# Score columns of the far rows on ScalarE, and beta2 moved from X to the residual copy

## The edit

In layers 0 and 1, X is only multiplied by g2; beta2 is left out of it. The rows of the softmax sum to one, so the aggregate lacks exactly one beta2, and the residual another. VectorE doubles beta2 of the first two layers once, and GpSimd writes X + 2 beta2 into h. In half A this comes right after the product; in half B it comes in the next layer, behind the masks and around the first variances. The sums then add to h and not to X. The last layer keeps its two operations on X. The far half's score columns, three small operations, go from VectorE to ScalarE, between its second norms of half B, and the exponential of tile 2 now follows the last of these norms.

```diff
--- before.py
+++ after.py
@@ -84,6 +84,7 @@
         ffn_col = sb("ffn_col", [P, 3, KD])
         out_col = sb("out_col", [P, HALVES + 1, KD])
         attn_bias = sb("attn_bias", [P, L])
+        attn_bias8 = sb("attn_bias8", [P, L])
         k_dot = sb("k_dot", [P, L, 2])
         neg_sum = sb("neg_sum", [P, L, 2])
         s_raw = sb("s_raw", [P, NT, 2])
@@ -216,6 +217,8 @@
         ff_moved = sem("ff_moved")
         z_ready = sem("z_ready")
         x_ready = sem("x_ready")
+        betas_doubled = sem("betas_doubled")
+        residual_ready = sem("residual_ready")
         n1_ready = sem("n1_ready")
         front_ready = sem("front_ready")
         front_done = sem("front_done")
@@ -350,9 +353,21 @@
                 l, half = divmod(u, HALVES)
                 t = half * UR + r
                 pool.wait_ge(z_ready, u * UR + r + 1)
-                step(pool.tensor_tensor(X[:, t, 0:D], h[:, t], row_s[:, l, 2], ALU.mult))
-                pool.tensor_tensor(X[:, t, 0:D], X[:, t, 0:D], row_s[:, l, 3] if l < L - 1 else x_in[:, t], ALU.add)\
-                    .then_inc(x_ready, 1)
+                ins = pool.tensor_tensor(X[:, t, 0:D], h[:, t], row_s[:, l, 2], ALU.mult)
+                if l < L - 1:
+                    ins.then_inc(x_ready, 1)
+                else:
+                    step(ins)
+                    pool.tensor_tensor(X[:, t, 0:D], X[:, t, 0:D], x_in[:, t], ALU.add).then_inc(x_ready, 1)
+
+            def residual(u, r):
+
+                l, half = divmod(u, HALVES)
+                t = half * UR + r
+                pool.wait_ge(x_ready, u * UR + r + 1)
+                if u == r == 0:
+                    pool.wait_ge(betas_doubled, 1)
+                pool.tensor_tensor(h[:, t], X[:, t, 0:D], row_s[:, l, 3], ALU.add).then_inc(residual_ready, 1)
 
             pool.memset(neg_half[:], -0.5).then_inc(norm_consts, 1)
             pool.memset(eps_row[:], EPS).then_inc(norm_consts, 1)
@@ -378,8 +393,14 @@
                         own_edge(UR + 3)
                 for t in range(NT):
                     mask(B, t)
+                if l:
+                    residual(A - 1, 0)
+                    residual(A - 1, 1)
                 for r in range(UR):
                     power(0, r, r + 1, A * UR + r + 1)
+                if l:
+                    residual(A - 1, 2)
+                    residual(A - 1, 3)
                 for r in range(UR):
                     power(0, UR + r, UR + r + 1, B * UR + r + 1)
                     if l == L - 1 and r % 2:
@@ -412,6 +433,8 @@
                                 power(1, t0 + r, t0 + r + 1, u * UR + r + 1)
                             if r:
                                 affine(u, r - 1)
+                                if l < L - 1:
+                                    residual(u, r - 1)
                             if l == L - 1 and r == UR - 1:
                                 power(2, 0, 1, 1)
                         if l == L - 1:
@@ -560,7 +583,10 @@
                     done[r] = step(dve.reciprocal(rden[:, tile[r]:tile[r] + 1], sums[r][:, D:D + 1]))
                 for r in rows:
                     need(done[r])
-                    dve.scalar_tensor_tensor(h[:, tile[r]], sums[r][:, 0:D], rden[:, tile[r]:tile[r] + 1], X[:, tile[r], 0:D],
+                    if l:
+                        dve.wait_ge(residual_ready, (l - 1) * NT + tile[r] + 1)
+                    dve.scalar_tensor_tensor(h[:, tile[r]], sums[r][:, 0:D], rden[:, tile[r]:tile[r] + 1],
+                                             h[:, tile[r]] if l else X[:, tile[r], 0:D],
                                              ALU.mult, ALU.add).then_inc(agg_moved, 1)
                 for r in rows:
                     dve.wait_ge(agg_moved, u * UR + r + 1)
@@ -686,6 +712,8 @@
                     for i in range(1, L):
                         for w in range(2):
                             step(dve.tensor_tensor(attn_row[:, i, w], attn_row[:, i, w], row_s[:, i - 1, 2], ALU.mult))
+                    dve.tensor_tensor(row_s[:, 0:L - 1, 3], row_s[:, 0:L - 1, 3], row_s[:, 0:L - 1, 3], ALU.add)\
+                        .then_inc(betas_doubled, 1)
                 if part == 2:
                     need(steps[0])
                     step(dve.tensor_reduce(neg_sum[:, 1:L], attn_row[:, 1:L], mybir.AxisListType.X, ALU.add))
@@ -693,6 +721,7 @@
                     need(steps[0])
                     step(dve.tensor_tensor(attn_bias[:, 1:L], attn_bias[:, 1:L], k_dot[:, 1:L, 1], ALU.add))
                     need(step(dve.tensor_scalar(neg_sum[:, 1:L], neg_sum[:, 1:L], -1.0, None, ALU.mult)))
+                    need(step(dve.tensor_scalar(attn_bias8[:, 1:L], attn_bias[:, 1:L], 1.0 - SLOPE, None, ALU.mult)))
 
             def start_dots(w, a, b):
                 for t in range(a, b):
@@ -853,7 +882,6 @@
                         second_shift(B, r)
                 if l + 1 < L:
                     second_shift(B, UR - 1)
-                    columns(l + 1, 1)
             front_first(1, 0)
             second_shift(GNN - 1, UR - 1)
             front_stats(1, 1)
@@ -917,6 +945,14 @@
 
                     act.wait_ge(t_ready, u * NT + UR)
                 act.activation(H_row[:, u % HALVES], h_bank[:, 0:U], ACT.Copy).then_inc(h_copied, 1)
+
+            def far_columns(l):
+
+                act.wait_ge(s_ready, (l + 1) * NT)
+                act.activation(s8[:, UR:NT], s_ij[:, UR:NT, 1], ACT.Copy, scale=1.0 - SLOPE)
+                act.activation(s2[:, UR:NT], s_ij[:, UR:NT, 1], ACT.Copy, scale=SLOPE)
+                act.activation(c8[:, UR:NT], s_ij[:, UR:NT, 0], ACT.Identity, scale=1.0 - SLOPE, bias=attn_bias8[:, l:l + 1])\
+                    .then_inc(cols_ready, 1)
 
             def copy_near_h(l):
                 act.wait_ge(near_h_bcast, l)
@@ -1087,9 +1123,12 @@
                     copy_near_h(l + 1)
                     copy_s(l + 1, 0)
                     for r in range(UR):
+                        if r == UR - 1:
+                            far_columns(l + 1)
                         second_norm(B, r)
-                        if r < UR - 1:
+                        if r < UR - 2:
                             exps(HALVES * (l + 1), r)
+                    exps(HALVES * (l + 1), UR - 2)
                 else:
                     for r in range(UR):
                         front_second(0, r)
```

## What the kernel has to compute

```python
# GNN, L = 3 layers, mask = adj + I > 0
for l in range(L):
    si, sj = x @ attn_w[l, :d], x @ attn_w[l, d:]
    scores = si[:, :, None] + sj[:, None, :] + attn_b[l]
    scores = where(scores >= 0, scores, 0.2 * scores)
    attn = softmax(where(mask, scores, -inf), axis=-1)
    agg = einsum('bij,bjd->bid', attn, x)
    h = layernorm(x + agg, g1[l], beta1[l])
    ff = gelu(h @ W1[l] + b1[l]) @ W2[l] + b2[l]
    x = layernorm(h + ff, g2[l], beta2[l])
# around it: x + GNN(layernorm(x)), then x + FFN(layernorm(x)) with experts
```

## Where the time went without the edit

| | before |
|---|---|
| profiled execution | 367.94 us |
| span of the slowest core (core 0) | 366.1 us |
| spans of all cores | 359.4 to 366.1 us |
| TensorE matmul busy | 317.9 us (87%) |
| VectorE busy | 280.6 us (77%) |
| ScalarE busy | 215.1 us (59%) |
| GpSimd busy | 202.5 us (55%) |
| GpSimd g2 product L353 (24 tiles) | 17.4 us, 727 ns each |
| mean granted TensorE clock, core 0 | 0.971 |
| granted clock, core 0, 122 to 126 us, 126 to 130 us | 0.67, 0.50 |

### Its profile

One profiled execution on the slowest core, in us unless ns is written; L12 is line 12 of the kernel. 1 busy time (PEld: TensorE's weight loads), 2 busy tenths in 40 slices (PEclk: granted clock), 3 DMA queues, 4 the chain that ended last, 5 costly groups with the idle time before them and its releaser, 6 DMA issues. The chain is left out here.

```text
span 366.1 us, 5315 instructions; the slowest of 8 cores (359.4 to 366.1 us)
## 1 busy us (share of the span) xinstructions
PE 317.9 (87%) x1778; PEld 219.6 (60%) x1778; DVE 280.6 (77%) x764; ACT 215.1 (59%) x346; POOL 202.5 (55%) x303
## 2 busy tenths in 40 slices
PE   2468999889799689999979967999896999999996
PEld 0456867448358467855835845785482586354485
DVE  5989798696979988879697999886947847946521
ACT  2692578784473347679546435767925653854742
POOL 2499353498506756739860676677998644700000
PEclk9999999999989789999998989999999899999999
DMA  6999300330110000013211000300340000000101
GB/s 179 263 278 317 108 0 4 115 115 2 57 60 0 0 2 1 0 59 94 81 57 58 2 0 0 115 2 0 88 143 2 1 2 2 0 2 0 57 2 57
DMA packets 11437, 21.28 MB, mean 58 GB/s; under 512 B 1425, under 2 KB 8081, under 8 KB 11282
## 3 DMA queue, kind: packets, MB, share of 16 engines
q1 hardware_dynamic: 11120, 20.88, 18.7%
q10 hardware_dynamic: 290, 0.07, 0.2%
HBM read 19.89 MB, written 1.05 MB: 57 GB/s over the span
## 5 line engine op out<-in xcount | busy, mean ns | idle before, releaser
L1193 PE MATMUL agg<-X,prob 128*128 128x257 f32 x288 | 75.7, 418 | 6.4 <-ACT prob L937 6.3
L1193 PEld LDWEIGHTS agg<-X,prob 128*128 128x128 f32 x288 | 58.8, 211 | 18.2 <-ACT prob L937 9.4
L1257 PE MATMUL ff<-w2s,prob 128*128 128x256 f16 x576 | 64.9, 273 | 0.6 <-DVE prob L585 0.6
L336 POOL TENSOR_TENSOR prob<-prob,nbr_t 128x512 f32<-128x512 f32 x40 | 48.5, 1233 | 24.6 <-DVE prob L533 24.6
L1257 PEld LDWEIGHTS ff<-w2s,prob 128*128 128x128 f16 x576 | 56.1, 98 | 8.3 <-DVE prob L585 1.2
L1233 PE MATMUL work<-inT,w1s 128*128 128x512 f16 x192 | 50.1, 402 | 9.7 <-DVE prob L585 7.6
L892 ACT ACTIVATE h<-h,shift,rstd 128x256 f32<-128x256 f32 x48 | 27.8, 596 | 42.3 <-DVE shift L462 41.9
L937 ACT ACTIVATE prob<-prob,s 128x512 f32<-128x512 f32 x48 | 33.7, 717 | 26.2 <-POOL prob L336 24.7
L319 POOL TENSOR_TENSOR var_e<-mv,eps_row 128x1 f32<-128x1 f32 (+1 forms) x66 | 15.0, 228 | 58.2 <-DVE mv L570 21.2
L1233 PE MATMUL agg<-inT,w1s 128*128 128x512 f16 x192 | 45.4, 386 | 0.5 <-DVE prob L585 0.5
L320 POOL TENSOR_TENSOR rstd<-var_e,neg_half 128x1 f32<-128x1 f32 (+1 forms) x66 | 38.2, 579 | 5.2
(11 more groups left out here) (139 smaller groups left out, 572.5 us busy)
## 6 DMA issues: line engine op xcount, KB each, us to landing
chunk<-in_w SPq DMA_DIRECT2D x20, 512.0 KB, 4.2
prob<-in_adj SPq DMA_DIRECT2D x8, 512.0 KB, 14.3
row_s<-in_rows SPq DMA_DIRECT2D x1, 1536.0 KB, 25.7
h<-in_x SPq DMA_DIRECT2D x2, 512.0 KB, 4.8
nbr<-in_x SPq DMA_DIRECT2D x2, 512.0 KB, 3.8
attn_row<-in_attn_rows SPq DMA_DIRECT2D x1, 512.0 KB, 24.8
out<-nbr_t SPq DMA_DIRECT2D x2, 256.0 KB, 2.1
out<-nbr_t SPq DMA_DIRECT2D x4, 128.0 KB, 1.9
```

The source lines that it names most:

```text
L336: pool.tensor_tensor(prob[:, 1 - half, t], prob[:, 1 - half, t], nbr_t[:, t, half * U:(half + 1) * U], ALU.subtract)\
L1193: ins = pe.matmul(sum_bank[half][r][:, 0:D + 1], prob[:, 1 - half, t, r * P:(r + 1) * P], X[:, t, :], start=(t == 0 or bool(near) and t == ...
L1257: ins = pe.matmul(ff[r % 2][:, 0:D], hid[:, k, i, r * P:(r + 1) * P], w2s[:, slot, j, k], start=(k == 0 and i + j == 0), stop=(k == KH - 1 ...
```

## A guess before measuring

The prediction took TensorE, with its 16 aggregation matmuls, to end last at the two layer borders. 0.7 us gained by earlier score columns and 0.7 us lost behind the masks sum to about zero: 369 us, range 365.5 to 377.5.

## Timing with the edit

New time over old: 0.9931, so faster.

The changed kernel took 365.17 us (median of 19 runs, lowest 362.82) against 368.44 us (19 runs, lowest 364.20) of the kernel before: ratio 0.9931, 95% interval 0.9902 to 0.9960, about 2.5 us. In a second comparison the same two kernels gave 0.9957 (0.9931 to 0.9984), about 1.6 us.

A forecast was written before the change was run, and what follows sets the result against it.

The forecast's parts named there:

- VectorE's freed time mostly turns into waiting for TensorE: At the layer borders: row maxima can begin roughly 1.1 us sooner, but the broadcast waits for TensorE's 16 aggregation matmuls, 6.48 us.
- The last score columns come 0.35 us sooner: Second half's score columns at each border: without GpSimd's beta2 addition beside VectorE's dot product, TensorE's matmuls start sooner; 0.7 us gained.
- The first two additions behind the masks cost 0.36 us at each border, the other two nothing: Behind the second half's masks: two additions need 1.46 us against 1.10 idle, 0.7 us lost; the others fall into a later wait.
- Two times 0.35 gained, two times 0.36 lost, about zero: Sum over both borders: 0.7 us gained by earlier score columns, 0.7 us lost by late norms; slight lean to gain.
- The strongest way to a slower kernel, GpSimd late in the last layer: Moved additions delay VectorE's residual sums about 1.5 us in each of two layers, GpSimd passes it on; end near 372 us.
- a change within 2% was expected: Whole kernel time: within 2% of before, chance 0.89; faster by over 2%, 0.07; slower by over 2%, 0.04.

## Looking back

### Why the forecast of about zero missed the gain

The main cause of the measured gain: GpSimd's beta2 addition no longer stands beside VectorE's score dot product at the border. The last score columns come 0.34 us sooner, TensorE idles that much less, and the time at the lower clock is shorter. Before, at 9 of 16 borders (two on each of eight cores), the clock stayed low for 6.8 us and the 16 aggregation matmuls ahead of the guard's broadcast took 6.4 to 6.5 us (a long border, below); after, they took 4.9 to 5.3 us at fourteen borders and 3.70 at two. With the same arithmetic but the operation put back at the border, the kernel took 0.9998 of before (0.9966 to 1.0030), and 6 of 16 borders were long again; with it behind the masks the ratio was 0.9931 in one comparison and 0.9957 in another, and none of 32 borders was long. The placement alone is not shown to be enough: without the columns on ScalarE, the beta2 part took 0.9992 of before.

How the two borders became 2.4 us shorter can be estimated from the traces. A long border took 38.1 us and an ordinary one 37.1 before, so nine long ones of sixteen cost about 1.2 us per core: that half is the clock. The earlier score columns give 2 x 0.34 = 0.7 us at any clock. The rest, about 0.5 us, comes only with the columns on ScalarE as well: an ordinary border took 36.7 us with the beta2 part alone and about 36.5 with both, and 35.6 where the clock did not fall at all.

Step by step, in the order of the forecast:

- **VectorE's freed time mostly turns into waiting for TensorE.** Right. H, the guard whose broadcast the far tiles need, came 1.15 us sooner after the start of the 16 matmuls, and the broadcast still waited for them at 14 of 16 borders. The 1.15 us are not the columns alone: with only these moved H came 0.75 us sooner, and the time was 0.9995 of before. The columns pay once TensorE is quick: with gaps filled by repeated transposes, H is the later one, 4.9 us after the start of the matmuls with the columns on VectorE and 3.6 us with the whole change.
- **The last score columns come 0.35 us sooner.** Right, with its size: the four score transposes with their waits took 4.49 us before and 4.15 us at most borders after. The dot product fell from 0.74 to 0.40 us.
- **The first two additions behind the masks cost 0.36 us at each border, the other two nothing.** The sum was right, 0.33 us, but by luck. The first two made GpSimd's first variance 0.4 us late, and a later wait took that up: from the first shift operation of half A to its first transpose it was 2.37 us before and after. The other two additions, which the forecast put into a later wait, run beside VectorE's shift operation (the small step ahead of a tile's norm) for the last tile of half A. That operation took 0.58 to 0.59 us and not 0.16 at all 16 borders, and the transposes 1.37 us and not 1.04. With no addition behind the masks both were 0.16 and 1.04 again.
- **Two times 0.35 gained, two times 0.36 lost, about zero.** This step failed. It took the 6.48 us of the 16 matmuls as given and moved only their start. They were so long because TensorE had idled 1.4 and 1.9 us just ahead of them and ran at the lower clock; with 0.34 us less idle time the low stretch was 3.4 us and not 6.8. On core 3 the matmuls went from 6.44 to 5.33 us. Over eight cores the two borders took 72.9 us instead of 75.3.
- **What was not forecast at all: a part is given back.** In the last layer's half B, where TensorE waits as well, all eight cores had a low stretch of the clock after the change and only one before. From the end of the second border to the end of the kernel the mean went from 118.0 to 119.0 us, of which 0.33 are the late transposes. Between the borders it was the other way: six cores had a low stretch before and two after, and the mean fell from 53.4 to 53.1 us in spite of the late transposes. The sum of the profile, 2.4 gained at the borders and 0.7 lost in the rest, is 1.7 us, and the measured gains are 1.6 and 2.5 us. Why the low stretches fall where they do is not shown.
- **The strongest way to a slower kernel, GpSimd late in the last layer.** It didn't happen. Without a low stretch of the clock, the time from the first transpose after the first border to the second border was 52.8 us and not 52.4, and 0.33 of that are the transposes.

The forecast of 369 us, in a range from 365.5 to 377.5, rested on three runs of the kernel before with a median of 376.89 us. The 19 runs of that kernel have a median of 368.44, and the changed kernel's is 365.17, just below the range. That a change within 2% was expected came true; with a range that mostly held the spread of the repeats, this says little about the mechanism.

The page SBUF — State Buffer of the Trainium skill ("Who interferes with whom" and "SBUF: two separate sides") calls the port pair of VectorE and GpSimd an exclusive lock, taken on VectorE's side also by an operation with two SBUF inputs, against a GpSimd operation that reads SBUF. The traces agree: the dot product, with h and attn_row in SBUF, went from 0.39 to 0.74 us beside a GpSimd operation, the shift from 0.16 to 0.58, and the row maxima that read one input from PSUM stayed within 734 to 751 ns in the changed kernel, whatever GpSimd did.

The page TensorE: Matmul & The Clock Gate of the Trainium skill ("What's actually happening") says that the throttled state is the default and activity releases it. The kernel before with repeated transposes in its gaps agrees: on core 3 the granted clock was 1.00 over 10 us at a border where it had been 0.66, and the kernel took 0.9962 of the time.

What stays open: whether the beta2 part without the columns gains anything. Its borders were 1.7 us shorter in the profile, the rest of the kernel 1.2 us longer, and its ratio was 0.9992 (0.9954 to 1.0029). A kernel that keeps GpSimd's last two additions away from the shift operation was not run.

### What to carry to other kernels

Where TensorE waits between short pieces of work, its clock is part of the sum: price the matmuls behind such a wait at both levels, and ask whether the change shortens the idle time ahead of them. An operation on GpSimd can cost VectorE time when both want SBUF (here 0.35 us on a dot product and 0.42 us on an operation of one column), so its place can matter more than its existence. A forecast term that comes out at the right size can still be the wrong term; look at which operation actually waited. Two changes that each gain nothing measurable can gain together when a step waits for the later of two engines.

### What the runs showed of the hardware

- VectorE's row maxima over 512 columns show which inputs matter beside GpSimd. In the changed kernel, on core 0 (minimum, median, maximum in ns):

```profile
L472 DVE CUSTOM_DVE_ANT_0 junk<-work,nbr,u_half x24: 734/744/751, 17.3 to 223.4; 128x512 bf16<-128x512 f32 x24
...
L472 DVE CUSTOM_DVE_ANT_0 junk<-first_s,nbr x8: 678/828/1632, 27.5 to 221.8; 128x512 bf16<-128x512 f32 x8
```

  work lies in PSUM, first_s in SBUF: beside GpSimd's mask operations the second form took up to 0.95 us more than its shortest, and the first form varied by 0.02 us.
- 0.34 us less idle time decided over 3.4 us of TensorE at the lower clock: the clock stayed low for 6.8 us at 19 of 40 borders in the three kernels with the late score columns, and at 1 of 48 in the three executions with the early ones.
- 14 more transposes at each border, of no use to the result, made the kernel before 0.4% faster (0.9927 to 0.9997).
